# Row-tiled spread of the pixel weights and a shorter router in a two-layer mixture convolution

**Trace summary.** One profiled execution on the slowest core, in us unless ns is written; L12 is line 12 of the kernel. 1 busy time (PEld: TensorE's weight loads), 2 busy tenths in 40 slices (PEclk: granted clock), 3 DMA queues, 4 the chain that ended last, 5 costly groups with the idle time before them and its releaser, 6 DMA issues.

```text
span 4599.1 us, 205869 instructions
## 1 busy us (share of the span) xinstructions
PE 4355.5 (95%) x86720; PEld 2449.8 (53%) x86720; DVE 4052.6 (88%) x8955; ACT 2889.8 (63%) x4719; POOL 2421.2 (53%) x2052
## 2 busy tenths in 40 slices
PE   4889999999999999999999999999999999999996
PEld 2545555555555545555555555555655555555552
DVE  7999989889898988998989898899998999888861
ACT  3566666666666666666666666666666666666654
POOL 2545555555555545555555555555555555555542
PEclk9999999999999999999999999999999999999999
DMA  6668889898898888888888898888888888887865
GB/s 191 160 152 231 240 223 241 222 240 240 228 236 229 232 216 227 239 233 227 227 235 235 219 239 211 236 230 229 239 220 237 231 236 237 232 211 198 213 164 172
DMA packets 350701, 1018.55 MB, mean 221 GB/s; under 512 B 74608, under 2 KB 93264, under 8 KB 349776
## 3 DMA queue, kind: packets, MB, share of 16 engines
q1 hardware_dynamic: 349776, 1005.30, 82.8%
HBM read 257.38 MB, written 134.22 MB: 85 GB/s over the span
## 4 chain that ended last, share of the span: by engine, by line
PE 71%; DVE 19%; issue 6%; SPq 1%; DMA 1%; ACT 1%; POOL 1%; DVEq 0%; ACTq 0%; POOLq 0%
PE p_l L898 17%; PE p_dil L908 17%; PE p_v L898 16%; PE p_pool L918 11%; PE p_w L889 6%; PE p_misc L870 2%; DVE beats L531 2%; DVE image L591 2%; DVE bst L408 2%; DVE p_v L618 2%; DVE image L607 1%; DVE rw L624 1%; DMA seams<-norm 1%; DVE rw L630 1%; DVE diff L552 1%
## 5 line engine op out<-in xcount | busy, mean ns | idle before, releaser
L801 POOL TENSOR_TENSOR norm<-scaled,norm 128x512 f16<-128x512 f32 x1024 | 1136.8, 1110 | 1823.8 <-ACT norm L722 1823.8
L759 ACT ACTIVATE rw<-p_w 128x512 f32<-128x512 f32 x1536 | 869.7, 595 | 1471.0 <-PE p_w L889 1426.3
L898 PE MATMUL p_l<-norm,w_l 128*32 128x512 f16 x9216 | 1101.1, 381 | 43.5 <-DVE image L607 22.0
L908 PE MATMUL p_dil<-dil_wins,w_v 128*32 128x512 f16 x18432 | 1117.5, 383 | 9.7 <-issue 9.7
L898 PE MATMUL p_l<-seams,w_l 128*32 128x512 f16 x9216 | 1104.0, 381 | 7.2 <-issue 7.2
L898 PE MATMUL p_v<-seams,w_v 128*32 128x512 f16 x9216 | 1102.8, 381 | 3.3 <-issue 3.3
L898 PE MATMUL p_v<-norm,w_v 128*32 128x512 f16 x9216 | 1100.0, 381 | 5.4 <-issue 5.3
L712 ACT ACTIVATE scaled<-image,coef 128x512 f32<-128x512 f32 x1024 | 829.4, 810 | 109.7 <-POOL norm L801 69.6
L722 ACT ACTIVATE norm<-image,coef 128x512 f16<-128x512 f32 x1024 | 824.8, 805 | 6.0 <-DMA seams<-norm 4.9
L808 POOL TENSOR_TENSOR base<-base,rw 128x512 f32<-128x512 f32 x512 | 662.3, 1294 | 252.8 <-DVE rw L624 252.5
L918 PE MATMUL p_pool<-seams,w_pool 128*32 128x512 f16 x6144 | 766.5, 381 | 1.1 <-issue 1.1
(11 more groups left out here) (90 smaller groups left out, 5655.2 us busy)
## 6 DMA issues: line engine op xcount, KB each, us to landing
seams<-norm SPq DMA_DIRECT2D x832, 325.0 KB, 5.5
dil_wins<-norm SPq DMA_DIRECT2D x1856, 130.0 KB, 3.5
image<-in_x SPq DMA_DIRECT2D x256, 512.0 KB, 5.8
out_y<-image SPq DMA_DIRECT2D x256, 512.0 KB, 3.9
xs<-in_x SPq DMA_DIRECT2D x468, 256.0 KB, 6.1
seams<-norm SPq DMA_DIRECT2D x192, 260.0 KB, 4.4
dil_wins<-norm SPq DMA_DIRECT2D x192, 97.5 KB, 2.9
seams<-norm SPq DMA_DIRECT2D x192, 65.0 KB, 4.1
```

The source lines that it names most:

```text
L759: nc.scalar.activation(rw[m][:], p_w[spread_bank(k % TU, m)][:], ACT.Copy, scale=UNSCALE[m]).then_inc(rw_ready, 1)
L801: nc.gpsimd.tensor_tensor(dst[:, :, LO, :], scaled[layer][:], dst[:, :, HI, :], ALU.subtract).then_inc(lo_ready[layer], 1)
L898: last = mm(dst[b * C:b * C + C, :, :], weights[:, kw, wp, tap * C:tap * C + C], rows, start=m == 0, stop=m == len(todo) - 1)
L908: last = mm(p_dil[b * C:b * C + C, :, :], w_v2[:, kw, wp, C * (b // 2):C * (b // 2) + C], win[:, (EVEN, ODD)[b % 2], t * QT:t * QT + QT, x ...
```

**Old kernel.**

- time, median of 3 (lowest to highest): 4610.1 us (4581.65 to 4617.18)
- profiled execution: time, span: 4600.95 us, 4599.1 us
- granted clock of TensorE, mean: 0.989 of full speed
- TensorE matmuls busy: 4355.5 us (95%)
- VectorE busy: 4052.6 us (88%)
- ScalarE busy: 2889.8 us (63%)
- GpSimd busy: 2421.2 us (53%)
- chain that ended last, by engine: TensorE 71%, VectorE 19%, issue 6%

**Task.**

```python
def layer0(x):                       # x = _gn(image); the image gets image + layer0(_gn(image))
    g = jnp.mean(x, axis=(2, 3))
    h = jax.nn.relu(g @ gw1.T + gb1)
    glog = h @ gw2.T + gb2
    slog = jnp.einsum('bchw,nc->bnhw', x, sw) + sb[None, :, None, None]
    weights = jax.nn.softmax(glog[:, :, None, None] + slog, axis=1)
    wt = jnp.moveaxis(weights, 1, -1)
    _, idx = lax.top_k(wt, 2)
    mask = jnp.sum(jax.nn.one_hot(idx, 4, dtype=wt.dtype), axis=-2)
    w = wt * mask
    w = jnp.moveaxis(w / jnp.maximum(jnp.sum(w, axis=-1, keepdims=True), 1e-6), -1, 1)
    out = x * w[:, 0:1]
    out = out + _conv2d(x, k1, kb1, 1) * w[:, 1:2]
    out = out + _conv2d(x, k2, kb2, 2) * w[:, 2:3]
    return out + _avgpool3x3(x) * w[:, 3:4]

x = x + layer0(_gn(x))
x = x + conv3x3(_gn(x), weight) + bias
```

**Patch.** Before, the weights of one operation are spread by eight matmuls, two row groups by four bands, each over all 128 rows with 32 columns of weights; the selecting weights `sel` are zero outside of the operation's 32 rows. Operations 1 and 2 come ahead of `p_v1`, operation 3 ahead of `p_dil`, into two banks in turn. After, one matmul for each row group and operation reads only that operation's 32 rows and writes all 128 columns, and all three operations are spread ahead of `p_v1`, into the two `p_w` banks and into `p_pool`, the bank in which the pooled sum is built later in the tile. So the wait for the third product of the tile before (`pool_weighted`) moves from the pooled sum to the spread, and the pooled sum waits for ScalarE's copy of the third weights.

In the router one subtraction replaces three (the comparison tiles become one buffer read with two strides), one reduction replaces two operations for the maximum and one replaces two for the sum. The router's steps follow VectorE's sum without a break, except for the first one; before they were spread through the tile. Memsets and loads of the set-up change with the buffers.

```diff
@@ -43,6 +44,7 @@
 STAT_AHEAD = 22
 X_LOADS = 4
 TURN = 4
+ROUTER_STEPS = 13
 X_TILES = 3
 
 PADW = 2
@@ -98,7 +100,7 @@
         w_v2 = sb("w_v2", [P, 3, 2, 2 * C], F16)
         w_sw = sb("w_sw", [P, 2, B4 * N_OPS], F16)
         w_pool = sb("w_pool", [P, 2, 2 * C], F16)
-        sel = [sb(f"sel{m}", [P, QU, P], F16) for m in range(1, N_OPS)]
+        sel = sb("sel", [P, QU, P], F16)
         idn = sb("idn", [P, P], F16)
         avg_sb = sb("avg_sb", [P, P])
         gw1_sb = sb("gw1_sb", [P, HID])
@@ -120,12 +122,14 @@
         rbias = [sb(f"rbias{j}", [P, N_OPS]) for j in range(2)]
 
         logit = sb("logit", [P, N_OPS, XCOLS])
-        beats1 = sb("beats1", [P, N_OPS + 1, XCOLS])
-        beats2 = sb("beats2", [P, N_OPS + 2, XCOLS])
-        beats3 = sb("beats3", [P, N_OPS + 3, XCOLS])
-        diff1 = sb("diff1", [P, N_OPS, XCOLS])
-        diff2 = sb("diff2", [P, N_OPS, XCOLS])
-        top = sb("top", [P, 2, XCOLS])
+        WON = 2 * N_OPS
+        beats_flat = sb("beats", [P, ((N_OPS - 1) * WON + 1) * XCOLS])
+        beats = beats_flat[:, 0:(N_OPS - 1) * (WON - 1) * XCOLS].rearrange("p (d m x) -> p d m x", d=N_OPS - 1, x=XCOLS)
+        lost = beats_flat[:, 0:(N_OPS - 1) * (WON - 1) * XCOLS].rearrange("p (d y) -> p d y", d=N_OPS - 1)[:, :, 0:N_OPS * XCOLS]
+        won = beats_flat[:, XCOLS:XCOLS + (N_OPS - 1) * WON * XCOLS].rearrange(
+            "p (d y) -> p d y", d=N_OPS - 1)[:, :, 0:N_OPS * XCOLS]
+        diff = sb("diff", [P, N_OPS - 1, N_OPS, XCOLS])
+        top = sb("top", [P, XCOLS])
         expo = sb("expo", [P, N_OPS, XCOLS])
         rden = sb("rden", [P, XCOLS])
         w_px = sb("w_px", [P, N_OPS, QU, 2, B4 * HALVES], F16)
@@ -198,9 +202,9 @@
         STAGED = [(stage_v1, [w_v1[:, :, p_, :] for p_ in (HI, LO)]), (stage_l1, [w_l1[:, :, p_, :] for p_ in (HI, LO)]),
                   (stage_v2, [w_v2[:, :, p_, :] for p_ in (HI, LO)]),
                   (stage_sw, [w_sw[:, p_, :] for p_ in (HI, LO)])]
-        N_TAPS = 3 * len(vertical_taps()) + B4 + N_OPS - 1
-
-        small = [(avg_sb[:], avg), (idn[:], ident),
+        N_TAPS = 3 * len(vertical_taps()) + B4
+
+        small = [(avg_sb[:], avg), (idn[:], ident), (sel[:].rearrange("p q m -> p (q m)"), select),
                  (w_pool[:, 0, :], vpool), (gb1_sb[:], gb1), (gw2_sb[:], gw2t), (gb2_sb[:], gb2), (sb_sb[:], sb_),
                  (biases[:, 0:1], kb1), (biases[:, 1:2], kb2), (biases[:, 2:3], l1b)]
         small += [(gw1_sb[C * b:C * b + C, :], gw1t) for b in range(B4)]
@@ -266,9 +270,9 @@
             def close(self):
                 assert self.k == self.per, (self.k, self.per)
 
-        def spread_bank(t, m):
-
-            return (3 * t + m - 1) % 2
+        def spread_bank(m):
+
+            return (p_w[0], p_w[1], p_pool)[m - 1]
 
         X_END = 2 * NU - STAT_AHEAD
 
...
@@ -518,7 +517,7 @@
 
             def router_stages(g):
                 n, u = place(g)
-                s = Order(dve, router_step, g, 17)
+                s = Order(dve, router_step, g, ROUTER_STEPS)
                 dve.wait_ge(logits_ready, g + 1)
                 dve.wait_ge(gate_ready, n + 1)
                 bias = rbias[n % 2][:].rearrange("p (n o) -> p n o", o=1).to_broadcast([P, N_OPS, XCOLS])
@@ -527,45 +526,33 @@
                 yield True
                 s.wait()
 
-                for d, b in ((1, beats1), (2, beats2), (3, beats3)):
-                    s.mark(nc.vector.tensor_tensor(b[:, d:N_OPS, :], logit[:, 0:N_OPS - d, :],
+                for d in (1, 2, 3):
+                    s.mark(nc.vector.tensor_tensor(beats[:, d - 1, d:N_OPS, :], logit[:, 0:N_OPS - d, :],
                                                    logit[:, d:N_OPS, :], ALU.is_ge))
-                s.mark(nc.vector.tensor_tensor(top[:], logit[:, 0:2, :], logit[:, 2:4, :], ALU.max))
-                yield True
-                s.wait()
-                s.mark(nc.vector.tensor_tensor(diff1[:], beats1[:, 1:N_OPS + 1, :], beats1[:, 0:N_OPS, :],
-                                               ALU.subtract))
-                s.mark(nc.vector.tensor_tensor(diff2[:], beats2[:, 2:N_OPS + 2, :], beats2[:, 0:N_OPS, :],
-                                               ALU.subtract))
-                s.mark(nc.vector.tensor_tensor(top[:, 0, :], top[:, 0, :], top[:, 1, :], ALU.max))
-                yield True
-                s.wait()
-                s.mark(nc.vector.tensor_tensor(diff1[:], diff1[:], diff2[:], ALU.add))
-                peak = top[:, 0:1, :].to_broadcast([P, N_OPS, XCOLS])
+                s.mark(nc.vector.tensor_reduce(top[:], logit[:].rearrange("p n x -> p x n"), AX.X, ALU.max))
+                yield True
+                s.wait()
+
+                s.mark(nc.vector.tensor_tensor(diff[:].rearrange("p d m x -> p d (m x)"), won, lost, ALU.subtract))
+                peak = top[:].rearrange("p (o x) -> p o x", o=1).to_broadcast([P, N_OPS, XCOLS])
                 nc.vector.tensor_tensor(logit[:], logit[:], peak, ALU.subtract).then_inc(exp_in, 1)
                 yield True
                 s.wait()
-                s.mark(nc.vector.tensor_tensor(diff2[:], beats3[:, 3:N_OPS + 3, :], beats3[:, 0:N_OPS, :],
-                                               ALU.subtract))
-                yield True
-                s.wait()
-                s.mark(nc.vector.tensor_tensor(diff1[:], diff1[:], diff2[:], ALU.add))
+                s.mark(nc.vector.tensor_tensor(diff[:, 0], diff[:, 0], diff[:, 1], ALU.add))
+                yield True
+                s.wait()
+                s.mark(nc.vector.tensor_tensor(diff[:, 0], diff[:, 0], diff[:, 2], ALU.add))
                 yield True
                 s.wait()
                 dve.wait_ge(exp_done, g + 1)
 
-                s.mark(nc.vector.scalar_tensor_tensor(expo[:], diff1[:], 0.0, expo[:], ALU.is_ge, ALU.mult))
-                yield True
-                s.wait()
-                s.mark(nc.vector.tensor_tensor(top[:], expo[:, 0:2, :], expo[:, 2:4, :], ALU.add))
-                yield True
-                s.wait()
-
-
-                s.mark(nc.vector.tensor_tensor(top[:, 0, :], top[:, 0, :], top[:, 1, :], ALU.add))
-                yield True
-                s.wait()
-                s.mark(nc.vector.reciprocal(rden[:], top[:, 0, :]))
+                s.mark(nc.vector.scalar_tensor_tensor(expo[:], diff[:, 0], 0.0, expo[:], ALU.is_ge, ALU.mult))
+                yield True
+                s.wait()
+                s.mark(nc.vector.tensor_reduce(top[:], expo[:].rearrange("p n x -> p x n"), AX.X, ALU.add))
+                yield True
+                s.wait()
+                s.mark(nc.vector.reciprocal(rden[:], top[:]))
                 yield True
                 s.wait()
                 recip = rden[:].rearrange("p (o x) -> p o x", o=1).to_broadcast([P, N_OPS, XCOLS])
@@ -662,10 +649,10 @@
             def step(s):
                 router = router_stages(s + 2) if has(s + 2) else nothing()
                 stages = ends(s)
-                order = (("residual", "router", "router", "sum", "router", "router", "sum", "early", "product",
-                          "product", "router", "product", "router", "late", "x"),
-                         ("residual", "router", "router", "sum", "router", "router", "sum", "router", "product",
-                          "mid1", "router", "router", "product", "late1", "product", "x"))
+                order = (("residual", "router", "sum", "router", "router", "router", "router", "sum", "early", "product",
+                          "product", "product", "late", "x"),
+                         ("residual", "sum", "router", "router", "router", "router", "router", "router", "sum",
+                          "product", "mid1", "product", "late1", "product", "x"))
                 for t in range(TU):
                     k = s * TU + t
                     streams = dict(sum=sum_stages(k - 1), residual=residual(k - LAG * TU - 1),
@@ -756,7 +743,7 @@
             def op_weights(k, m):
                 act.wait_ge(pw_ready, 3 * k + m)
                 need(act, READERS[m], k)
-                nc.scalar.activation(rw[m][:], p_w[spread_bank(k % TU, m)][:], ACT.Copy,
+                nc.scalar.activation(rw[m][:], spread_bank(m)[:], ACT.Copy,
                                      scale=UNSCALE[m]).then_inc(rw_ready, 1)
 
             def step(s):
@@ -842,7 +829,7 @@
 
             def logits_read(n, u):
 
-                pe.wait_ge(router_step, (n * NU + u + 2) * 17 + 1)
+                pe.wait_ge(router_step, (n * NU + u + 2) * ROUTER_STEPS + 1)
 
             def group_mean(layer, n):
                 pe.wait_ge(mean_in[layer], n + 1)
@@ -879,16 +866,17 @@
                     last = nc.tensor.transpose(p_tr[:, h * P:(h + 1) * P], src, idn[:])
                 last.then_inc(tr_ready, 1)
 
-            def spread(n, u, t, ops):
+            def spread(n, u, t):
 
                 k = n * NT + u * TU + t
-                need(pe, rw_ready, 3 * k + ops[-1] - 2)
-                for m in ops:
```

(28 more changed lines are left out.)

**After the run.** Run time went down by 2.9%.

The changed kernel takes 4472.35 us (median; 4469.92 to 4476.98) against 4612.27 us for the kernel before beside it: a ratio of 0.9711, with a 95% interval of 0.9668 to 0.9754. That is 140 us less, inside the forecast range of 4300 to 4530 us and of the forecast sign, but 67 us short of the likeliest time.

A forecast was written before the change was run, and what follows sets the result against it. TensorE was taken to bound the kernel, with VectorE close behind at 88%. From 4610 us, less 190 to 230 on the spread, less some waits, plus the new wait, the likeliest time was 4405 us, range 4300 to 4530.

The forecast's parts named there:

- TensorE as the bound: Whole kernel: TensorE's matmuls are busy 95% of the span, and the chain of waits lies on it for 71%.
- The spread's saving of 230 us: TensorE's spread of weights: two sets of three matmuls side by side take 0.23 us a tile, saving 0.45 us, 230 us.
- the saving set for a partial overlap: TensorE's spread: if the three matmuls of a set only partly overlap, 0.3 to 0.4 us a tile, 150 to 200 us.
- The lighter router as a condition: VectorE, 88% busy, limits TensorE's gain; merged router operations save 1.2 us a unit, keeping it under an 8.5 us tile.
- The reason given for the long operations: VectorE's router: operations on SBUF alone stretch when GpSimd works, a sum costing 711 ns against 212 ns elsewhere.
- The waits: TensorE's waits: 32 us for router weights and some of 46 us for ScalarE's copies go; 30 us for the third product comes.
- the new wait for the third product: Ahead of TensorE's spread: it needs the third product of the tile before; 30 us left for it.
- The row that the prediction had read: Timeline before the change: one third product ends at 2507.46, 0.40 us after the spread began; a lighter router should bring it earlier.
- The strongest way to a slower end: TensorE's spread: three matmuls run one after another, third product delays every second tile by 0.4 us, 100 us; 4710 us.

**Why the prediction was right, and what it sized wrongly.**

**The main cause.** The kernel became faster because the spread of the pixel weights costs TensorE less: six matmuls over 32 rows and 128 columns, in sets of three that run side by side, in place of 24 over 128 rows and 32 columns. The kernel with all else of the change but with the 24 matmuls of the old form took 0.9976 of the time before; with the new form it took 0.9711. The new spread with the old router took 0.9683, and the new router with the old spread 0.9974. In the profiles TensorE was busy 129.3 us less, and the span fell by 131.0 us.

**TensorE as the bound: right.** It was taken to set the time, with its matmuls busy 95% of the span. It is so after, too, and its idle time hardly moved (243.6 to 241.9 us).

**The spread's saving of 230 us: the mechanism was right, the size was not.** The prediction counted six groups of 0.11 us before and two after, 0.45 us a tile. The sets do run as predicted, with 0.12 us from one to the next. What the count left out is that two sets of another shape cannot be put between the sums for their streaming alone: after the last group of layer 1's sums the spread starts 0.31 us later where a group of the same shape starts after 0.21 us, and `p_v` starts 0.20 us after the second set, not 0.12 us. In the middle of a unit the spread so adds about 0.43 us to a tile, where the old one added 0.64 by the same medians. At a unit's start, where the transposes and logits had forced a change of shape in both kernels, the spread takes 0.32 us from its first start to `p_v`; before, it took 0.45 us there and 0.22 us ahead of the dilated sum:

```profile
2490.27 0.62 PE L889 MATMUL p_w<-w_row,sel 128*32 128x256 f16 x16
2490.72 0.38 PE L898 MATMUL p_v<-seams,w_v 128*32 128x512 f16 x1
...
2509.47 0.39 PE L889 MATMUL p_w<-w_row,sel 128*32 128x256 f16 x8
2509.69 0.61 PE L908 MATMUL p_dil<-dil_wins,w_v 128*32 128x512 f16 x8
```

Per unit of two tiles that is 0.22 us saved in the middle and 0.33 us at the start, 0.55 us in all. The distance between the transposes that open two consecutive units agrees: the lower quartile of 255 such distances is 16.57 us before and 16.02 us after. 0.55 us in 256 units are 141 us, where 230 were forecast for three matmuls side by side and 190 to 230 entered the sum. The measured time lies 67 us above the likeliest one, and this term, 49 to 89 us short, is as large as that. Even the saving set for a partial overlap, 150 to 200 us, was too high, though the overlap was full. Of two kernels with one more matmul on two columns of data in each tile, put between the dilated and the pooled sum, the one in row form held up the pooled sum by 0.2 us (2.15 us from sum to sum in the median, 1.95 us without it) and took 71.5 us longer than the one in the shape of its neighbours, which left that distance at 1.95 us. By the same lower quartiles the row form added 0.43 us to a unit and the other form 0.05 us.

The page "TensorEngine Tiling (Array Packing)" of the Trainium skill, section "Key Properties", says that changing the tiling mode drains the engine. These traces agree in so far as each change costs about 0.1 us; the ends of matmuls are modelled in them, so the draining itself is not seen. Another page of the Trainium skill, "TensorE: Matmul & The Clock Gate", section "Measured speedup vs the span model", counts some 4 ns of issue for each further tile of a pack. The three starts of a set here lie within 0.01 us, in the median 7 ns from the first to the third, which agrees.

**The lighter router as a condition: this step failed.** The prediction let VectorE, busy at 88%, limit how much of TensorE's gain would count, and took 1.2 us a unit off its router. VectorE in fact saved 1.9 us a unit (489.5 us over 256), and that was worth nothing measurable beside the new spread: with the old router VectorE was busy 92% and the kernel took 0.9683 of the time before, against 0.9711 with the new one, intervals that overlap. The kernel before shows why: VectorE waited 255.9 us for layer 1's sums and 90.1 us for the pooled sum, and both waits for TensorE simply grow, to 394.5 and 219.8 us, when it has less to do. The reason given for the long operations, that GpSimd at work stretches them, does fit the trace before: the sum of two halves of 128x64 took 225 ns in the median where GpSimd was idle (95 cases) and 997 ns where it worked (161 cases).

**The waits: the signs were right, the sizes were not.** The 32 us for the router's weights and some of the 46 us for ScalarE's copies were to go, and 30 us for the third product to come. Of the 78.4 us, 64.6 went, but the new wait for the third product took 69.2 us and the one of the pooled sum for the third copy 12.0 us. About half of the former falls on two places of an image: the spreads that open units 1 and 12 of each 16, ahead of which VectorE also works on the statistics of an image, waited 34.3 us in all. With the old router and the new spread the wait for the third product was 78.1 us, so a lighter router hardly helps it. The row that the prediction had read, where the third product ended 0.40 us after the spread's start, was no typical one: in the median of 511 pairs of tiles before, the product ended 1.0 us ahead of the spread, and in 106 of them behind its start, by 90 us in all. That sum, and not one row, was the size to go by.

**The strongest way to a slower end** was that the three matmuls of a set run one after another and the third product holds the spread back; the starts within 0.01 us rule out its first condition, and the wait came to 69.2 us where 100 were set.

TensorE's granted clock, in the mean over its stretches at 2.4 and at 1.2 GHz, was 0.986 of full speed in the profile after and 0.989 in that of before, which is worth 0.3% or 13 us by an estimate from these means. Other executions of the kernel before lay between 0.987 and 0.991, so this is not put down to the change.

**What to carry to other kernels.**

Where small matmuls read only a few rows each, try one row tile for each operation, with outputs in different banks: here six such matmuls did the work of 24 (no run put two outputs into one bank). Count for such an insertion not the streaming alone but also about 0.1 us for each change of the array's shape, and put it where the shape changes anyway, as behind the transposes here, where it was 0.1 us cheaper. Work taken off an engine that waits for the bounding one, here even at 88% busy, buys time only as far as the trace shows the bounding engine waiting for it: with the new router alone VectorE was busy 431 us less, two waits of TensorE fell by 13.5 us, and the kernel gained 11 us.

**What was not expected of the hardware.**

A change between 128 by 32 and 32 by 128 tiles held TensorE up for about 0.1 us each way: 0.31 us from start to start where the same shape takes 0.21 us, and 0.20 us where it takes 0.12 us. A reduction over four values at a stride (128x128 to 128x32) took VectorE 378 to 392 ns, longer than an elementwise operation on the same 128x128 elements (284 and 287 ns for two of them in the kernel after). For the sum it still replaced two operations of 711 and 177 ns, of which the first had been stretched from the 212 ns that its shape took elsewhere; for the maximum, in place of 212 and 178 ns, it gained next to nothing.
